# Reordering block 0 of a transformer kernel: queue orders, pipeline stages and PSUM banks

### What does this kernel compute?

```python
def attn_layer(x, Wqkv, qs, ksc, Wo):       # 16 heads of 64, windows of 32
    q, k, v = split(x @ Wqkv)
    q = l2norm(q) * qs; k = l2norm(k) * ksc
    q = q * cos * scale + rotate_half(q) * sin * scale
    k = k * cos / scale + rotate_half(k) * sin / scale
    return local_attention(q, k, v) @ Wo
def ffn_layer(x, g, bln, W1, b1, W2, b2):
    a, gate = split((layernorm(x) * g + bln) @ W1 + b1)
    return a * gelu(gate) @ W2 + b2
def stack(x):
    for i in range(6):
        x = attn_layer(shift_tokens(x), ...) + x
        x = ffn_layer(shift_tokens(x), ...) + x
    return x
x = x + 0.5 * stack(layernorm(x))           # block 0
x = x + causal_attention(layernorm(x))
x = x + 0.5 * stack(layernorm(x))           # block 1
```

### What does the change do?

Block 0 gets 6 pipeline stages instead of 5, other PSUM banks, and other lists for TensorE, ScalarE, VectorE and GpSimd. Each list keeps its operations, once for each tile. SyncE's list stays as it is, except that it looks for the last stage one step later. On TensorE both projections `project_qk` 0 and 1 stand at the head of the step, the key and query transposes in one run, and the FFN input between `p_times_v` and `project_out`. The guard for `s < 0` keeps the weight chunks from being split before the first step; `s - 0` is without effect.

```diff
@@ -226,7 +226,7 @@
-        STAGES = 5
+        STAGES = 6
         LAYER_STAGES = 3
         SPLIT_LAG = 1
         CHUNKS_AT = {4 + k: (k,) for k in range(W_CHUNKS)}
@@ -234,8 +234,8 @@
         Banks = namedtuple("Banks", "qk v q k s p o y mean var spread gate up down")
-        BANKS = [[Banks(qk=[1, 5, 4, 3], v=[0, 4], q=[6, 7], k=[6, 6], s=[5, 7], p=[1, 2],
-                        o=[2, 0], y=2, mean=5, var=4, spread=6, gate=6, up=1, down=1)],
+        BANKS = [[Banks(qk=[1, 6, 4, 3], v=[6, 4], q=[0, 1], k=[6, 2], s=[0, 1], p=[7, 5],
+                        o=[4, 2], y=2, mean=7, var=6, spread=6, gate=5, up=7, down=0)],
                  [Banks(qk=[2, 4, 0, 2], v=[4, 1], q=[2, 4], k=[5, 0], s=[2, 5], p=[0, 1],
                         o=[6, 4], y=4, mean=7, var=0, spread=0, gate=0, up=3, down=3),
                   Banks(qk=[1, 4, 7, 3], v=[7, 1], q=[5, 5], k=[2, 6], s=[2, 5], p=[1, 7],
@@ -292,6 +292,8 @@
             if blk == 0:
                 L, j = TURNS[s] if 0 <= s < len(TURNS) else (2 * DEPTH, None)
                 return [(L + 1, k) for k in CHUNKS_AT.get(j, ())] if L + 1 < 2 * DEPTH else []
+            if s < 0:
+                return []
             L = DEPTH + s // 4
             return [(L + 1, k) for k in PART_CHUNKS[s % 4]] if L + 1 < 2 * DEPTH else []
@@ -464,29 +466,29 @@
                 last.then_inc(down_done, 1)
             def full_step(at):
-                run(at[1], project_qk, 1)
-                run(at[3], transpose_p, 1)
-                run(at[1], project_qk, 3)
-                run(at[1], project_qk, 2)
-                run(at[2], transpose_k, 0)
-                run(at[3], transpose_p, 0)
-                run(at[2], scores, 1)
-                run(at[3], p_times_v, 1)
-                run(at[4], spread)
-                run(at[2], scores, 0)
+                run(at[0], project_qk, 0)
+                run(at[0], project_qk, 1)
                 run(at[3], p_times_v, 0)
+                run(at[0], project_qk, 3)
                 run(at[4], ffn_gate)
                 run(at[4], ffn_up)
+                run(at[3], project_out)
                 run(at[2], project_v, 1)
-                run(at[3], project_out)
+                run(at[4], ffn_down)
+                run(at[3], mean)
+                run(at[1], transpose_k, 0)
+                run(at[1], transpose_k, 1)
                 run(at[1], transpose_q, 1)
                 run(at[1], transpose_q, 0)
-                run(at[4], ffn_down)
+                run(at[0], project_qk, 2)
                 run(at[2], project_v, 0)
-                run(at[3], mean)
-                run(at[1], transpose_k, 1)
-                run(at[0], project_qk, 0)
+                run(at[1], scores, 1)
                 run(at[3], variance)
+                run(at[2], transpose_p, 1)
+                run(at[2], transpose_p, 0)
+                run(at[1], scores, 0)
+                run(at[3], spread)
+                run(at[2], p_times_v, 1)
             def layer_step(at):
                 run(at[2][1], scores, 1)
@@ -696,26 +698,26 @@
             act.wait_ge(n_x, (NORM_BASE[2] if blk else 0) + 1 + 1)
             def full_step(at):
+                run(at[2], squares, 3)
+                run(at[3], place_k, 0)
+                run(at[3], place_k, 1)
+                run(at[3], place_q, 1)
+                run(at[2], squares, 2)
+                run(at[4], place_v, 0)
+                run(at[5], ln_squares)
+                run(at[3], place_q, 0)
+                run(at[2], log_sums)
+                run(at[4], place_p, 1)
+                run(at[4], place_p, 0)
+                run(at[3], exponentials, 1)
+                run(at[2], first_guess)
+                run(at[1], squares, 0)
+                run(at[2], halo)
+                run(at[1], squares, 1)
+                run(at[4], place_o)
+                run(at[5], gelu)
+                run(at[3], exponentials, 0)
                 run(at[3], place_v, 1)
-                run(at[4], ln_squares)
-                run(at[2], place_k, 1)
-                run(at[1], squares, 0)
-                run(at[3], place_v, 0)
-                run(at[1], squares, 1)
-                run(at[2], place_q, 1)
-                run(at[1], squares, 3)
-                run(at[3], place_p, 1)
-                run(at[2], place_k, 0)
-                run(at[1], squares, 2)
-                run(at[3], place_p, 0)
-                run(at[1], log_sums)
-                run(at[1], first_guess)
-                run(at[1], halo)
-                run(at[2], exponentials, 1)
-                run(at[3], place_o)
-                run(at[4], gelu)
-                run(at[2], exponentials, 0)
-                run(at[1], place_q, 0)
             def layer_step(at):
                 run(at[1][1], log_sums)
@@ -973,35 +975,35 @@
             def full_step(s, at):
                 run(at[1], sine, 0)
+                run(at[1], sine, 1)
                 run(at[1], sum_squares, 1)
-                run(at[1], sum_squares, 0)
+                run(at[1], cosine, 0)
+                run(at[1], cosine, 1)
+                run(at[5], hidden)
+                run(at[4], add_attention)
+                run(at[5], add_ffn)
+                run(at[3], inverse_sum, 1)
+                run(at[3], sum_of_exp, 0)
+                run(at[1], cosine, 3)
+                run(at[4], less_mean)
+                weights(s, 0)
+                run(at[3], inverse_sum, 0)
                 run(at[1], sum_squares, 3)
-                run(at[1], cosine, 1)
-                run(at[1], sine, 1)
+                run(at[1], cosine, 2)
+                run(at[1], sum_squares, 2)
+                run(at[1], sine, 2)
+                run(at[4], variance_eps)
                 run(at[2], row_max, 1)
-                run(at[1], sum_squares, 2)
                 run(at[2], less_max, 1)
-                run(at[4], over_deviation)
-                run(at[1], cosine, 3)
-                run(at[1], sine, 2)
-                run(at[1], cosine, 2)
-                run(at[2], row_max, 0)
-                run(at[2], less_max, 0)
-                weights(s, 0)
-                run(at[1], sine, 3)
-                run(at[4], hidden)
-                run(at[2], sum_of_exp, 1)
-                run(at[3], add_attention)
-                run(at[2], inverse_sum, 1)
                 run(at[0], round_x)
                 if s == 0:
                     dve_norm_scale(dve, 0, range(1, CHUNKS))
-                run(at[4], add_ffn)
-                run(at[3], less_mean)
-                run(at[2], sum_of_exp, 0)
-                run(at[3], variance_eps)
-                run(at[2], inverse_sum, 0)
-                run(at[0], cosine, 0)
+                run(at[1], sine, 3)
+                run(at[4], over_deviation)
+                run(at[2], row_max, 0)
+                run(at[2], sum_of_exp, 1)
+                run(at[2], less_max, 0)
+                run(at[0], sum_squares, 0)
             def layer_step(s, at):
                 run(at[1][1], inverse_sum, 0)
@@ -1202,24 +1204,24 @@
                                         ALU.mult).then_inc(pn_done[h], 1)
             def full_step(s, at):
-                run(at[2], rotate, 2)
-                run(at[1], rest_of_x)
+                run(at[2], normalise_qk, 0)
                 run(at[3], normalise_p, 1)
-                run(at[1], tables)
-                run(at[2], normalise_qk, 2)
+                run(at[1], rotate, 1)
                 run(at[3], normalise_p, 0)
+                weights(s - SPLIT_LAG, 0)
+                run(at[1], floor_sums)
+                run(at[4], ln_root)
                 run(at[1], rotate, 0)
-                run(at[4], ln_root)
-                run(at[1], rotate, 1)
-                run(at[1], floor_sums)
+                run(at[0], rest_of_x)
+                run(at[1], rotate, 2)
+                run(at[0], tables)
                 run(at[1], refine, 1)
-                weights(s - SPLIT_LAG, 0)
                 run(at[1], refine, 2)
+                run(at[1], rotate, 3)
                 run(at[1], refine, 3)
                 run(at[1], refine, 4)
+                run(at[1], normalise_qk, 2)
                 run(at[1], normalise_qk, 1)
-                run(at[1], normalise_qk, 0)
-                run(at[1], rotate, 3)
                 run(at[1], normalise_qk, 3)
             def layer_step(s, at):
@@ -1378,7 +1380,7 @@
                 run(at[0][0], carry_v)
                 run(at[2][3], next_wo)
                 run(at[2][3], next_ffn)
-                for L, k in weights_to_split(1, 4 * s + 3):
+                for L, k in weights_to_split(1, 4 * (s - 0) + 3):
                     if L + 1 < 2 * DEPTH:
                         sp.wait_ge(w_split, (L + 1) * W_CHUNKS + 1)
                         load_w(sp, (L + 1) % DEPTH)
```

### What did one profiled run look like?

One profiled execution on the slowest core, in us unless ns is written; L12 is line 12 of the kernel. 1 busy time (PEld: TensorE's weight loads), 2 busy tenths in 40 slices (PEclk: granted clock), 3 DMA queues, 4 the chain that ended last, 5 costly groups with the idle time before them and its releaser, 6 DMA issues. The chain is left out here.

```text
span 2339.8 us, 73849 instructions; the slowest of 8 cores (2327.1 to 2339.8 us)
## 1 busy us (share of the span) xinstructions
PE 2103.6 (90%) x25237; PEld 1787.2 (76%) x25237; DVE 1832.2 (78%) x4309; ACT 1826.3 (78%) x3435; POOL 1735.0 (74%) x2188
## 2 busy tenths in 40 slices
PE   5899999999999999999999999999988778778987
PEld 4787888888888888888888888887874557666776
DVE  5788988888888888888888888888952458567775
ACT  2788888888888888888888889888862358667675
POOL 4788788888788788888788888788740168667765
PEclk8999999999999999999999999999996889889999
DMA  5112112121111212111111211112110010211111
GB/s 148 33 38 67 39 38 60 36 67 43 38 54 42 63 40 59 39 53 53 40 54 40 63 40 45 52 38 67 34 38 14 0 44 20 70 55 55 54 45 28
DMA packets 68865, 111.58 MB, mean 48 GB/s; under 512 B 9898, under 2 KB 39218, under 8 KB 66835
## 3 DMA queue, kind: packets, MB, share of 16 engines
q1 hardware_dynamic: 68500, 106.86, 16.0%
HBM read 46.93 MB, written 0.13 MB: 20 GB/s over the span
## 5 line engine op out<-in xcount | busy, mean ns | idle before, releaser
L1156 POOL TENSOR_TENSOR qk<-raw,scratch 128x512 f32<-128x512 f32 x468 | 597.1, 1277 | 129.4 <-DVE scratch L880 126.4
L1195 POOL TENSOR_TENSOR qk<-qk,inv 128x512 f32<-128x512 f32 x468 | 489.0, 1056 | 39.1 <-POOL qk L1156 20.8
L329 PE MATMUL bank<-w_hi,x_hi 128*128 128x512 f32 x702 | 330.6, 471 | 89.3 <-issue 52.7
L603 ACT ACTIVATE scratch<-bank 128x512 f32<-128x512 f32 x468 | 278.7, 598 | 133.3 <-PE bank L331 118.9
L870 DVE TENSOR_TENSOR raw<-bank,tab 128x512 f32<-128x512 f32 x468 | 318.6, 681 | 49.5 <-POOL tab L1142 27.5
L880 DVE TENSOR_TENSOR scratch<-bank,tab 128x256 f32<-128x256 f32 x936 | 347.5, 413 | 1.1 <-POOL tab L1142 1.0
L889 DVE TENSOR_REDUCE sums<-scratch 128x8 f32<-128x512 f32 x468 | 308.2, 678 | 30.7 <-ACT scratch L603 18.6
L341 PE MATMUL bank<-identf,qk 128*128 128x128 f32 x1872 | 280.3, 280 | 45.4 <-POOL qk L1195 34.8
L396 PE MATMUL bank<-pT,v_area 128*64 128x64 f32 x7488 | 271.5, 227 | 39.8 <-issue 39.1
L369 PEld LDWEIGHTS bank<-kT,qz 128*64 128x64 f32 x7488 | 237.2, 138 | 72.4 <-issue 72.4
L1201 POOL TENSOR_TENSOR scratch<-scratch,rinv 128x512 f32<-128x512 f32 x234 | 243.9, 1045 | 63.5 <-DVE rinv L911 63.5
(11 more groups left out here) (121 smaller groups left out, 3915.6 us busy)
## 6 DMA issues: line engine op xcount, KB each, us to landing
v_area<-v_area SPq DMA_DIRECT2D x234, 192.0 KB, 2.4
wraw<-w_qkv_dram SPq DMA_DIRECT2D x12, 1536.0 KB, 8.8
v_area<-v_area SPq DMA_DIRECT2D x105, 128.0 KB, 2.3
trig_sb<-trig_dram SPq DMA_DIRECT2D x96, 128.0 KB, 2.4
wo<-w_o_dram SPq DMA_DIRECT2D x12, 512.0 KB, 4.5
w<-w_dram SPq DMA_DIRECT2D x12, 341.0 KB
w<-w_dram SPq DMA_DIRECT2D x12, 128.0 KB
xm<-x_t_dram SPq DMA_DIRECT2D x1, 1024.0 KB, 6.2
```

The lines of the kernel that those rows point to most:

```text
L329: nc.tensor.matmul(out[:, :], hi, w_part(w_hi, a.L, k), start=True, stop=False)
L1156: nc.gpsimd.tensor_tensor(qk[:, i, :], cosp[:, i, :], sinp[:, i, :], ALU.add).then_inc(rope_done[i], 1)
L1195: nc.gpsimd.tensor_tensor(heads(qk[:, i, :]), heads(qk[:, i, :]), per_head(rnorm[:, i, :]), ALU.mult).then_inc(norm_done[i], 1)
```

### How fast was the old version?

| | |
|---|---|
| time, median of 3 | 2341.44 us (2339.84 to 2345.99) |
| profiled execution | 2341.88 us, span of its slowest core 2339.8 us |
| spans of the 8 cores | 2327.1 to 2339.8 us |
| TensorE (PE) busy | 2103.6 us, 90% |
| VectorE (DVE) busy | 1832.2 us, 78% |
| ScalarE (ACT) busy | 1826.3 us, 78% |
| GpSimd (POOL) busy | 1735.0 us, 74% |
| granted TensorE clock, mean | 0.967 on the slowest core |

### What happened to the run time?

Run time went down by 2.3%.

The changed kernel takes 2288.17 us against 2342.58 us of the kernel before in the same session: 54 us less, ratio 0.977 (95% interval 0.9753 to 0.9786). Now and then an execution on eight cores is disturbed and some per cent longer; the times of this document leave those executions out.

The account below looks back on a forecast made before the run. The prediction took TensorE's work, 16.35 us a step, as the bound, with a three-engine circle of about 16.5 us close above. From 2341 us, minus 42 for shorter steps, plus 9 for filling and draining: 2308 us, range 2274 to 2346.

Parts of the forecast that it names:

- The new banks take the 0.59 us gap away: Block 0, TensorE: projection of query part 0 no longer shares the FFN output's bank, so its 0.59 us wait goes.
- VectorE's wait for the variance matmul: Block 0, VectorE: its wait of 1.2 us a step for this matmul is moved behind other work.
- The circle that the forecast named: Block 0's new step: FFN output matmul through nineteen VectorE operations, 12 us for VectorE plus 4.5 us, about 16.5 us.
- TensorE's own limit, 16.35 us: Block 0: TensorE works 16.35 us of a 17.24 us step; no matmul order goes much below, 0.89 us open.
- 96 x 0.44 = 42 us: Block 0: a step falls to 16.8 us, so 96 steps at 0.44 us less save 42 us.
- 9 us once for filling and draining: Block 0's pipeline: a tile spends about half a step more in it, which costs 9 us once.
- The way to the other side: Block 0, ScalarE: key and query halves in one late burst; step 17.5 us, 34 us added, 2375 us; slower 0.20.

### Why was the prediction right in direction and too low in the gain?

The forecast was 2308 us, 33 us less than before; measured were 2288.17 us, 54 us less. The direction and the range held. The reason that it gave for the gain, the new banks, did not, so part of this was luck. Block 0 is a pipeline that takes one tile of 128 tokens a step; in a plain step the engines work on tiles only, in a step with a weight cast VectorE also casts a weight chunk for the next layer and GpSimd splits it.

**Main cause.** The old plain step was not set by TensorE's work but by a circle of waits through four engines, which is 17.24 us long in the trace of the kernel before. It runs from GpSimd's root sums (the sums of squares of keys and queries, ahead of the root) over ScalarE's operations from the logarithm to GELU, then VectorE's FFN product and its cast of the next x to fp32r. From there it goes by way of the low half of x, the rotary tables or the projection of query part 0 back to the root sums. The old kernel with only the cast of x moved ahead of the FFN product and the tables moved ahead of a rotation took 2291.6 us (one execution) instead of 2340.3 us: 49 of the 54 us. The trace of the new kernel shows the circle cut in the same places; no run moved the cast or the tables back in it.

```profile
start us, us, engine line op out<-in xcount [idle before <-releaser]
...
807.99 0.86 DVE L866 CAST x_hi<-xA 128x128 fp32r<-128x128 f32 x1
...
810.69 0.73 POOL L1144 TENSOR_TENSOR tab<-trig_sb,scales 128x256 f32<-128x256 f32 x1
...
812.08 1.40 DVE L882 TENSOR_TENSOR scratch<-bank,tab 128x256 f32<-128x256 f32 x4
...
815.78 0.86 DVE L962 SCALAR_TENSOR_TENSOR hid<-bank,bias,gate 128x128 f32<-128x128 f32 x3 [0.52 <-issue]
```

The cast of x starts at 807.99 us, 7.8 us ahead of the next FFN product (815.78 us) and 8.8 us after the one before it (2.1 us in the old trace), and the tables are ready at 811.4 us where their first reader starts at 812.1 us. TensorE is then busy, by the profile, for the whole of a plain step, 16.62 us.

**"The new banks take the 0.59 us gap away": this step failed.** The forecast took TensorE's longest gap, ahead of the projection of query part 0, as the cost of a PSUM bank shared with the FFN output. The old kernel with that bank alone changed went from 17.25 to 17.17 us a plain step and took 11 us less in all (4 to 17 by its interval), because the low half of x, which the projection needs as well, was ready only 0.1 us before the bank. The new kernel with the bank shared again took the same time as without (step 16.62 us). The gap was where TensorE met the circle, and not its cause.

**VectorE's wait for the variance matmul** did go away, as forecast, but was not what held the step up: in the old kernel with the two moves it is still there (0.71 us in one plain step), beside a plain step of 16.53 us.

**The circle that the forecast named was not the one.** It took FFN output, transposes, projection of part 2, squares and nineteen VectorE operations as the limit of the new step, 16.5 us, and added 0.3 us for lateness. In the new trace no such limit is seen in plain steps, since the profile shows no idle TensorE in them. The forecast did not ask which circle set the old step.

**"TensorE's own limit, 16.35 us": too low, by its working.** It is the share of TensorE's busy time in 500 us, times a plain step of 17.24 us; but those 500 us hold both kinds of step, whose mean is 280.4 / 16 = 17.5 us. Four plain steps of the old kernel alone have 65.92 / 4 = 16.48 us of busy TensorE each, and six of the new one 16.62 us. That the old lists with the two moves have 114.44 / 7 = 16.35 us is a coincidence with the forecast's figure. The number of matmuls is the same in all three. What adds 0.14 to 0.27 us to them in the new kernel, their order, the banks or waits too short to show, was not tested, nor was the new TensorE list by itself.

**"96 x 0.44 = 42 us": 8 us too low.** The forecast had one kind of step and took it to 16.8 us. Plain steps fell by 0.63 us, to 16.62 us; those with a weight cast only by 0.43 us, from 17.95 to 17.52 us. A layer of 16 tiles fell by 8.3 us, 0.52 us a step, so 50 us for 96 steps. For the steps with weight casts the trace of the new kernel suggests a reason that was not tested by a run: the cast of the weight chunk takes 1.38 instead of 0.42 us, and it and the 1.27 us split on GpSimd precede the root sums, for which ScalarE waits 1.43 us with the probabilities for TensorE behind it (0.71 us idle).

**"9 us once for filling and draining": did not appear, 13 us off.** The first matmul of the mean comes 2.75 us later than before, but that of the second layer's first tile comes 9.7 us earlier, and the stretch from the last layer's first to the last one of all is 10.8 us shorter, against 8.3 us for a layer between. The ends gained 3.9 us (9.7 + 10.8 - 2 x 8.3) instead of costing 9. Part of this is one irregular step at the start, 22.2 us in the old trace against 17.9 us in the new; why it was long was not looked for. With 50 us from the steps this makes the measured 54 us.

**The way to the other side** was a late burst on ScalarE that lengthens the step to 17.5 us. In plain steps it did not come about. Delays do cost that much there: with the low half of x put behind one rotation in the new kernel the plain step took 17.49 us, and the kernel 2369 us.

### What carries over to other kernels?

Where a software pipeline of several in-order queues repeats with a constant step longer than its fullest engine's work, follow the releases backwards through all engines until the same instruction comes round again; that circle sets the step, and the longest gap of the full engine can be only where it touches it, as here. Look for the stretch that the circles share and move the one operation out of it that does not need what stands ahead: here a cast of x behind a GELU it has nothing to do with, worth 24 us alone and 49 us with the next link, while closing the visible gap gave 11 to 14 us. Split steps by kind before multiplying by their number.

### What did the runs show of the hardware?

A VectorE cast from SBUF to SBUF that started in the middle of a tensor operation of GpSimd ended only after that operation. The cast of x (128x128) took 0.17 us at its shortest in the kernel before, and 1.30 us where it started 0.06 us after GpSimd's rotation of 1.28 us; it ended 0.07 us after it. Casts of x that started before a GpSimd operation, or up to 0.05 us after its start, took 0.17 to 0.22 us. In the new kernel every cast of x started 0.2 to 0.5 us after the start of a rotation and took 0.85 us or more, and every weight cast (128x512) started 0.2 us after one and took 1.38 instead of 0.42 us. VectorE's reductions and the products that read PSUM kept their 0.68 us beside the same GpSimd work. Each row is one instruction's duration in ns, least, median and most, 600 to 1100 us; before, then after.

```profile
L864 DVE CAST x_hi<-xA x28: 174/178/1302, 611.9 to 1086.8; 128x128 fp32r<-128x128 f32 x28
```

```profile
L866 DVE CAST x_hi<-xA x30: 851/871/1141, 602.5 to 1096.6; 128x128 fp32r<-128x128 f32 x30
```

The weight casts, before and after:

```profile
L842 DVE CAST w_hi<-wraw x12: 415/417/457, 660.4 to 1030.0; 128x512 fp32r<-128x512 f32 x12
```

```profile
L844 DVE CAST w_hi<-wraw x12: 1373/1378/1382, 631.3 to 991.1; 128x512 fp32r<-128x512 f32 x12
```

The Trainium skill, "GPSIMD Engine Reference", section "8. Key points", says that GpSimd shares its SBUF interfaces with VectorE and contends with its instructions in a 2-port perf mode or with two SBUF inputs; for these casts the traces agree, with 1.30 us against 0.17 us. "VectorE: DVE Perf Modes" of the Trainium skill, section "Mode 2×_2P", says that a copy within SBUF, fp32 too, can be of this 2-port kind while a tensor-tensor operation cannot. In the kernel before 11 of the 28 casts of x between 600 and 1100 us were held up like this, all in plain steps, where the low half of x waits for the cast. With the low half of x alone moved ahead of that rotation the cast took 0.17 us, but the plain step fell by only 0.08 us.

TensorE's busy time for the same number of matmuls in a plain step was 16.48 us in the kernel before, 16.35 us in it with the two moves and 16.62 us in the new one, each at the full granted clock (1.00). What makes the difference was not tested.
